# The first feed forward and the layer norms before and after it as one stage

### Which function is being tuned?

```python
def _layernorm(x, axis=-1, eps=1e-05):
    m = jnp.mean(x, axis=axis, keepdims=True)
    v = jnp.var(x, axis=axis, keepdims=True)
    return (x - m) / jnp.sqrt(v + eps)
...
        gate = jnp.einsum('bsd,hd->bsh', x, wg)
        up = jnp.einsum('bsd,hd->bsh', x, wu)
        h = jax.nn.silu(gate) * up
        return jnp.einsum('bsh,dh->bsd', h, wd)
...
    x = _layernorm(x + _L0_attn_ref(x, L0_attn_ln_gamma, L0_attn_ln_beta, L0_attn_w_qkv, L0_attn_w_out), axis=-1)
    x = _layernorm(x + _L0_ffn_ref(x, L0_ffn_w_gate, L0_ffn_w_up, L0_ffn_w_down), axis=-1)
    x = _layernorm(x + _L1_attn_ref(x, ...), axis=-1)
```

### What does the change do?

The three stages become one, and the two barriers between them go. Each group goes through first norm, feed forward and second norm in one software pipeline: while group g+1 is in its hidden part, group g+2 is centred and transposed for the first norm, group g-1 gets its residual and second norm, and group g+3 its first statistics; GpSimd takes the power of group g-1's second norm and then that of group g+2's first. The loops are unrolled in Python. VectorE centres X in place, so the buffer xn and the copy of xn to X on ScalarE are gone from here; the transposed first norm goes to a small buffer F_x of two groups, and only the second norm goes to XT. The numbers of matmuls, transposes, statistics, powers and gated products stay what they were.

```diff
--- before.py
+++ after.py
@@ -151,7 +151,7 @@
         def ln_sems(tag):
             return {k: sem(f"{tag}_{k}") for k in ("var", "rstd", "xn", "copied", "tr", "evac")}
 
-        LN = {tag: ln_sems(tag) for tag in ("ln0", "ln1", "ln2", "ln3")}
+        LN = {tag: ln_sems(tag) for tag in ("ln0", "ln3")}
 
         def ln_walk(eng, ahead, step):
 
@@ -497,71 +497,185 @@
         used[0] = 0
         F_th = carve(HC0 * GTOK).rearrange("p (c t) -> p c t", c=HC0)
         F_h = carve(2 * HC0 * GTOK).rearrange("p (u c t) -> p u c t", u=2, c=HC0)
...
+        F_x = carve(2 * GTOK).rearrange("p (u t) -> p u t", u=2)
+        F_st = carve(2 * GT * 6).rearrange("p (u j s) -> p u j s", u=2, j=GT)
+        F_mv = carve(2 * GT * 2).rearrange("p (u j s) -> p u j s", u=2, j=GT)
+        F_ve = carve(2 * GT).rearrange("p (u j) -> p u j", u=2)
+        F_rstd = carve(2 * GT).rearrange("p (u j) -> p u j", u=2)
+        NG = T // GT
+        (f_gate, f_up, f_th, f_mid, f_h, f_y, f_z, f_chain, f_var1, f_rstd1, f_xn1, f_xT_ps1, f_xT1, f_var2, f_rstd2, f_xn2, f_xT_ps2, f_xT2) = (
+            sem("f_" + x) for x in ("gate", "up", "th", "mid", "h", "y", "z", "chain", "var1", "rstd1", "xn1", "xT_ps1", "xT1", "var2", "rstd2",
+                                    "xn2", "xT_ps2", "xT2"))
+
+        def pair_of(g, c):
+
+            return 2 * ((g + c) % 2)
 
         def f_tensor(pe):
...
+            def turn(g, bank, ready, free, done):
+                pe.wait_ge(ready, g + 1)
+                if g:
+                    pe.wait_ge(free, g)
+                for j in range(GT):
+                    ins = nc.tensor.transpose(ps[:, bank, j * P:(j + 1) * P], X[:, GT * g + j, :], ident[:, :])
+                ins.then_inc(done, 1)
+
+            def hidden(g, c):
+                if c == 0:
+                    pe.wait_ge(f_xT1, g + 1)
+                if HC0 * g + c >= 2:
+                    pe.wait_ge(f_h, HC0 * g + c - 1)
+                pair = pair_of(g, c)
+                nc.tensor.matmul(ps[:, pair, :], wT[:, c, :], F_x[:, g % 2, :], start=True, stop=True).then_inc(f_gate, 1)
+                nc.tensor.matmul(ps[:, pair + 1, :], wT[:, 3 + c, :], F_x[:, g % 2, :], start=True, stop=True).then_inc(f_up, 1)
+
+            def output(g):
                 pe.wait_ge(f_h, HC0 * (g + 1))
...
+                if g >= 2:
+                    pe.wait_ge(f_z, g - 1)
                 for j in range(GT):
                     for c in range(HC0):
...
+                        ins = nc.tensor.matmul(ps[:, 6 + g % 2, j * P:(j + 1) * P], F_h[:, g % 2, c, j * P:(j + 1) * P], wT[:, 6 + c, :],
                                                start=(c == 0), stop=(c == HC0 - 1))
                 ins.then_inc(f_y, 1)
 
...
+            turn(0, 4, f_xn1, f_xT1, f_xT_ps1)
+            for c in range(HC0):
+                hidden(0, c)
+            turn(1, 4, f_xn1, f_xT1, f_xT_ps1)
+            for g in range(NG):
+                if g + 1 < NG:
+                    hidden(g + 1, 0)
+                    hidden(g + 1, 1)
+                if g + 2 < NG:
+                    turn(g + 2, 4, f_xn1, f_xT1, f_xT_ps1)
+                if g + 1 < NG:
+                    hidden(g + 1, 2)
+                if g:
+                    turn(g - 1, 5, f_xn2, f_xT2, f_xT_ps2)
+                output(g)
+            turn(NG - 1, 5, f_xn2, f_xT2, f_xT_ps2)
 
         def f_scalar(act):
...
+            def keep_x(g):
+                act.wait_ge(f_xT_ps1, g + 1)
+                nc.scalar.copy(F_x[:, g % 2, :], ps[:, 4, :]).then_inc(f_xT1, 1)
+
+            def hyperbolic(g, c):
+                act.wait_ge(f_gate, HC0 * g + c + 1)
+                if g:
+                    act.wait_ge(f_h, HC0 * g + c - 2)
+                nc.scalar.activation(F_th[:, c, :], ps[:, pair_of(g, c), :], ACT.Tanh, scale=0.5).then_inc(f_th, 1)
+
+            def keep_result(g):
+                act.wait_ge(f_xT_ps2, g + 1)
+                nc.scalar.copy(XT[:, g * GTOK:g * GTOK + GTOK], ps[:, 5, :]).then_inc(f_xT2, 1)
+
+            keep_x(0)
+            for c in range(HC0):
+                hyperbolic(0, c)
+            keep_x(1)
+            for g in range(NG):
+                if g + 1 < NG:
+                    hyperbolic(g + 1, 0)
+                    hyperbolic(g + 1, 1)
+                if g + 2 < NG:
+                    keep_x(g + 2)
+                if g + 1 < NG:
+                    hyperbolic(g + 1, 2)
+                if g:
+                    keep_result(g - 1)
+            keep_result(NG - 1)
 
         def f_vector(dve, steps):
...
+            chained = [0]
+
+            def after(ins):
+
+                ins.then_inc(f_chain, 1)
+                chained[0] += 1
+                dve.wait_ge(f_chain, chained[0])
+
+            def statistics(g, stats, moments, shifted, done):
+                u = g % 2
+                for j in range(GT):
+                    ins = nc.vector.bn_stats(stats[:, u, j, :], X[:, GT * g + j, :])
+                after(ins)
+                for j in range(GT):
+                    ins = nc.vector.bn_aggr(moments[:, u, j, :], stats[:, u, j, :])
+                after(ins)
+                nc.vector.tensor_scalar(shifted[:, u, :], moments[:, u, :, 1], EPS, None, ALU.add).then_inc(done, 1)
+
+            def centre(g, moments, scale, ready, done):
+                u = g % 2
+                dve.wait_ge(ready, g + 1)
+                for j in range(GT):
+                    x = X[:, GT * g + j, :]
+                    ins = nc.vector.tensor_scalar(x, x, moments[:, u, j, 0:1], scale[:, u, j:j + 1], ALU.subtract, ALU.mult)
+                ins.then_inc(done, 1)
+
+            def first_statistics(g):
+                statistics(g, st, mv, ve, f_var1)
+
+            def first_centre(g):
+                centre(g, mv, rstd, f_rstd1, f_xn1)
+
+            def gated(g, c):
+                k = HC0 * g + c + 1
+                pair = pair_of(g, c)
+                dve.wait_ge(f_th, k)
+                nc.vector.scalar_tensor_tensor(F_th[:, c, :], F_th[:, c, :], 1.0, ps[:, pair, :], ALU.add, ALU.mult).then_inc(f_mid, 1)
+                dve.wait_ge(f_mid, k)
+                dve.wait_ge(f_up, k)
+                nc.vector.scalar_tensor_tensor(F_h[:, g % 2, c, :], F_th[:, c, :], 0.5, ps[:, pair + 1, :], ALU.mult, ALU.mult).then_inc(f_h, 1)
+
+            def residual(g):
                 dve.wait_ge(f_y, g + 1)
...
+                xg = X[:, GT * g:GT * g + GT, :]
+                nc.vector.tensor_tensor(xg, xg, ps[:, 6 + g % 2, :].rearrange("p (j d) -> p j d", j=GT), ALU.add).then_inc(f_z, 1)
+                dve.wait_ge(f_z, g + 1)
+
+            def second_statistics(g):
+                statistics(g, F_st, F_mv, F_ve, f_var2)
+
+            def second_centre(g):
+                centre(g, F_mv, F_rstd, f_rstd2, f_xn2)
+
+            first_statistics(0)
+            first_statistics(1)
+            first_centre(0)
+            first_centre(1)
+            first_statistics(2)
+            for c in range(HC0):
+                gated(0, c)
+            for g in range(NG + 1):
+                if g:
+                    residual(g - 1)
+                    second_statistics(g - 1)
+                if g + 2 < NG:
+                    first_centre(g + 2)
+                if g + 1 < NG:
+                    gated(g + 1, 0)
+                if g:
+                    second_centre(g - 1)
+                if g + 1 < NG:
+                    gated(g + 1, 1)
+                if g + 3 < NG:
+                    first_statistics(g + 3)
+                if g + 1 < NG:
+                    gated(g + 1, 2)
+
+        def f_pool(pool):
+            def power(g, shifted, scale, ready, done):
+                pool.wait_ge(ready, g + 1)
+                nc.gpsimd.tensor_tensor(out=scale[:, g % 2, :], in0=shifted[:, g % 2, :], in1=half[:, 0:GT], op=ALU.pow).then_inc(done, 1)
+
+            for g in range(3):
+                power(g, ve, rstd, f_var1, f_rstd1)
+            for g in range(1, NG + 1):
+                power(g - 1, F_ve, F_rstd, f_var2, f_rstd2)
+                if g + 2 < NG:
+                    power(g + 2, ve, rstd, f_var1, f_rstd1)
 
 
         used[0] = 0
@@ -794,7 +908,7 @@
             sem("e_" + x) for x in ("var", "rstd", "xn", "xnT_ps", "xnT", "gate", "a", "ge", "h", "y", "x2", "x2T_ps", "xs"))
         o_z, o_rstd, o_xn = sem("o_z"), sem("o_rstd"), sem("o_xn")
         e_chain = sem("e_chain")
-        BEFORE = 8
+        BEFORE = 6
         AFTER_A = 2
         NG = T // GT
 
@@ -1604,10 +1718,7 @@
             ln_pool(pool, "ln0")
             barrier(pool)
             barrier(pool)
-            ln_pool(pool, "ln1")
-            barrier(pool)
-            barrier(pool)
-            ln_pool(pool, "ln2")
+            f_pool(pool)
             barrier(pool)
             barrier(pool)
             deep_pool(pool)
@@ -1621,11 +1732,7 @@
             barrier(act)
             a_scalar(act)
             barrier(act)
-            ln_scalar(act, "ln1")
```

(25 more changed lines are left out.)

### Where does the old version spend its time?

One profiled execution on the slowest core, in us unless ns is written; L12 is line 12 of the kernel. 1 busy time (PEld: TensorE's weight loads), 2 busy tenths in 40 slices (PEclk: granted clock), 3 DMA queues, 4 the chain that ended last, 5 costly groups with the idle time before them and its releaser, 6 DMA issues.

```text
span 4630.2 us, 166550 instructions
## 1 busy us (share of the span) xinstructions
PE 4285.4 (93%) x68635; PEld 2983.8 (64%) x68635; DVE 3690.3 (80%) x6994; ACT 3307.1 (71%) x9579; POOL 2155.5 (47%) x914
## 2 busy tenths in 40 slices
PE   5999997767999999999999999999999999999995
PEld 4888874444666666666566665666666666566663
DVE  5777776567999779897799977989779897698975
ACT  3666653336888668887688876888768887688872
POOL 0000001005666446664476644766447674466642
PEclk9999997998999999999999999999999999999997
DMA  1000000002322213232132321223212322132331
GB/s 58 1 2 1 2 8 12 0 2 59 80 75 76 71 43 79 72 80 71 43 78 73 80 71 43 76 75 77 74 41 75 78 75 76 38 76 71 78 82 49
DMA packets 222940, 257.47 MB, mean 56 GB/s; under 512 B 92550, under 2 KB 121248, under 8 KB 221024
## 3 DMA queue, kind: packets, MB, share of 16 engines
q1 hardware_dynamic: 218016, 244.64, 20.2%
q10 hardware_dynamic: 4160, 2.10, 0.2%
HBM read 27.59 MB, written 4.19 MB: 7 GB/s over the span
## 4 chain that ended last, share of the span: by engine, by line
PE 48%; POOL 14%; DVE 10%; issue 9%; ACT 2%; DMA 0%; POOLq 0%; ACTq 0%; DVEq 0%
PE ps L994 15%; PE ps L1089 6%; PE ps L1058 5%; PE ps L1100 5%; POOL arena L939 4%; POOL arena L934 4%; POOL arena L943 3%; PE ps L1032 3%; PE ps L1128 2%; PE ps L1118 2%; PE ps L1119 2%; PE ps L1068 2%; PE ps L1038 2%; DVE arena L1383 2%; DVE arena L1368 2%
## 5 line engine op out<-in xcount | busy, mean ns | idle before, releaser
L1250 ACT ACTIVATE arena<-ps,arena 128x64 f32<-128x64 f32 x3072 | 1197.4, 419 | 303.0 <-DVE arena L1397 302.9
L994 PE MATMUL ps<-Wqkv,XS 128*128 128x512 f32 x2320 | 1190.3, 624 | 22.3 <-ACT arena L1238 11.4
L947 POOL TENSOR_TENSOR arena<-arena 128x1024 f32<-128x1024 f32 x193 | 454.0, 2352 | 893.5 <-DVE arena L1368 893.5
L1250 ACT ACTIVATION_READ_ACCUMULATOR arena<-ps,arena 128x1 f32 x3072 | 674.6, 220 | 0.0
L939 POOL TENSOR_TENSOR arena<-arena,half 128x16 f32<-128x16 f32 x193 | 564.3, 2924 | 70.8 <-ACT arena L1250 33.8
L1089 PEld LDWEIGHTS ps<-arena 64*64 64x64 f32 x24576 | 399.6, 135 | 297.2 <-issue 296.1
L934 POOL TENSOR_TENSOR arena<-arena,half 128x16 f32<-128x16 f32 x194 | 562.6, 2900 | 29.9 <-DVE arena L1377 29.9
L994 PEld LDWEIGHTS ps<-Wqkv,XS 128*128 128x128 f32 x2320 | 377.6, 193 | 263.9 <-issue 221.8
L1374 DVE TENSOR_REDUCE floored<-arena 128x16 f32<-128x1024 f32 x387 | 469.6, 1213 | 43.8 <-ACT arena L1222 43.7
L943 POOL TENSOR_TENSOR arena<-arena 128x1024 f32<-128x1024 f32 x193 | 453.8, 2351 | 96.9 <-DVE arena L1368 96.9
L1222 ACT ACTIVATE arena<-ps 128x1024 f32<-128x1024 f32 x387 | 408.8, 1056 | 97.8 <-PE ps L994 97.5
(11 more groups left out here) (170 smaller groups left out, 7700.2 us busy)
## 6 DMA issues: line engine op xcount, KB each, us to landing
arena<-arena SPq DMA_DIRECT2D x1158, 128.0 KB
arena<-arena SPq DMA_DIRECT2D x770, 64.0 KB, 2.0
Wqkv<-in_L_ffn_Wqkv SPq DMA_DIRECT2D x7, 1536.0 KB, 6.0
XT<-X SPq DMA_DIRECT2D x48, 128.0 KB
XT<-X SPq DMA_DIRECT2D x48, 127.0 KB
Wo<-in_L_ffn_Wo SPq DMA_DIRECT2D x7, 512.0 KB, 4.0
W<-in_L_ffn_W SPq DMA_DIRECT2D x7, 341.0 KB
X<-in_L_attn_x SPq DMA_DIRECT2D x4, 512.0 KB, 6.1
```

The costliest lines, as they stand in the source:

```text
L947: nc.gpsimd.tensor_tensor(out=D_qk[:, 0, :], in0=D_t1[:, 0, :], in1=D_t2[:, 0, :], op=ALU.add).then_inc(d_q, 1)
L994: return nc.tensor.matmul(ps[:, 2 * j + c, :], XS[:, t * P:t * P + P], Wqkv[:, at], start=True, stop=True)
L1250: ins = nc.scalar.activation(D_p[:, 64 * at:64 * at + 64], ps[:, 6 + e, 64 * c:64 * c + 64], ACT.Exp, bias=D_bias[:, at:at + 1], scale=D_r ...
```

### How fast was the old version?

| what | value |
|---|---|
| time, median of 3 executions (lowest to highest) | 4625.67 us (4622.23 to 4631.16) |
| profiled execution: its own time / its span in the trace | 4631.98 us / 4630.2 us |
| busy over the whole span: TensorE, VectorE, ScalarE, GpSimd | 93%, 80%, 71%, 47% |
| ln1: VectorE from its first statistics to its last centring | 691.35 to 713.66 us |
| first feed forward: VectorE from its first gated product to its last residual | 718.52 to 780.82 us |
| ln2: first statistics on VectorE | 780.96 us |
| statistics of a group (L173), aggregation (L177), epsilon (L179) | 0.87, 0.38, 0.17 us |
| power on GpSimd (L201), mean | 1070 ns |
| transposes of one group (L211) in ln2 | 1.12 us |
| gate and up of one chunk (L521, L522) in the feed forward | about 1.72 us |
| output matmuls of one group (L529) in the feed forward | 2.84 us |
| tanh of a chunk (L542), copy to XT (L232), mean | 597, 585 ns |

### Faster or slower?

New time over old: 1.0056, so slower.

The changed kernel takes 4647.17 us (median of 5, 4642.34 to 4649.83); over the kernel before that is a ratio of 1.0056, 95% interval 1.0045 to 1.0067. It is slower by about half a per cent.

A forecast was written before the change was run, and what follows sets the result against it. VectorE was taken to become the joined stage's limit: 86 us of work, 12 of waits for GpSimd, some 5 of fill and 10 at the end, 113 to 115 against about 114; hence 4627 us, 4614 to 4643 in 8 of 10.

The forecast's parts named there:

- that the rest of the kernel stays as it was: Whole kernel: the old stretch of about 114 us becomes 113 to 115, so the total should stay near 4627 us.
- The sum for the edited stretch: Joined stage: VectorE's group work, waits for GpSimd, first fill and serial end sum to 113 to 115 us.
- VectorE's own work per group: Joined stage: 5.5 us for two norms, about 4.4 for six gated passes, 0.8 for the residual; 10.7 us a group.
- That VectorE becomes the limit: Joined stage: VectorE bounds it with 10.7 us of work a group, 86 us for eight groups.
- The wait for GpSimd: Joined stage: two powers in a row keep VectorE waiting about 2.4 us in each of five groups, 12 us.
- the overlap's gain is eaten: Joined stage: new waits, fill and serial end cancel the overlap's gain, leaving 113 to 115 us against about 114.
- That TensorE's loop takes about as long as VectorE's: Joined stage: with the GpSimd wait, TensorE's own loop about ties with VectorE's at 13 us a group.
- The way to the slower side that was named: Joined stage: waiting TensorE falls to a low clock, six groups take 3 us longer each, 4645 us; slower overall 0.25.

### Why was the prediction wrong?

The forecast was no change, 4627 us; measured were 4647 us, slower by a ratio of 1.0056.

- **The step that failed: that the rest of the kernel stays as it was.** The forecast summed only the stretch that the change edits (114 us before, 113 to 115 after) and carried the difference to the total; the effect on all other code it put at nothing, without a reason. The main cause of the measured outcome lies outside it, in the six inner layers. Writing the joined stage out in full moved TensorE's later code by 117 of the 256 instructions of a fetched block. A block boundary that had stood behind about the 45th of the last 128 matmuls of each layer, without a stall, then stood behind the 115th, and in five of six layers the fetch of the block behind it came only after the load of the next layer's 1.5 MB of Wqkv. In these five TensorE stopped there for 2.4 to 3.2 us and went on at the lower of its two clocks. The ends of the six layers, from the start of these matmuls to the transposes of the norm, took 58.9 us in sum instead of 33.4. Moving the changed kernel's later code on to a whole block took these ends back to 33.4 us and the time to 4628.07 us; leaving the code in place and issuing the load later took the time to 4629.00 us; moving TensorE's later code in the kernel before by the same 117 instructions made that kernel 4656.97 us, against its 4620.71 beside these runs.
- **The sum for the edited stretch came near by its total, not by its terms.** Forecast 113 to 115 us, measured 116.5. VectorE's own work per group was put at 10.7 us; with GpSimd's two powers in the other order, where no wait is left in it, a group took 9.74 us. That VectorE becomes the limit held only there and only just (VectorE was busy for 9.32 of these 9.74 us, TensorE for 9.08); in the changed kernel it was busy for 37.05 of 52 us in the middle of the stage, TensorE for 41.03. That errors in both directions came near the sum is luck.
- **The wait for GpSimd was seen but priced too low.** The forecast was about 2.4 us in each of five groups, 12 us. Each wait took 2.10 us, but TensorE, which stood still for 2.08 us with it, went on at the lower clock: the same 45 matmuls of a group kept it busy for 10.88 us at a granted clock of 0.87, and for 9.08 us at 1.00 with GpSimd's two powers in the other order. So the output matmuls came 1.82 us late for VectorE. In the other order both waits went, a group took 9.74 instead of 13.62 us and the stage 96.9 instead of 116.5 us, and the kernel 4633.56 us, with the loss in the layers still in it. So "the overlap's gain is eaten" was right, and the size of both was off: some 18 us of gain, and 20 us that ate it.
- **That TensorE's loop takes about as long as VectorE's** was right: with the wait in place each waits for the other in every group (TensorE 2.08 us, VectorE 1.82), and without it they are busy for 9.08 and 9.32 of 9.74 us.
- **The way to the slower side that was named**, 4645 us by a low clock in the joined stage, was near the measured time by luck. The clock did fall there for a part of each group, as it said (0.87 in the middle of the stage, where the feed forward had 0.95), but that cost 1.8 us a group and not 3, and the whole stage took only 1.9 us more than the three before.

In the two profiled executions the layers differ by 9.3 us where their ends differ by 25.5. About 7 us of the rest come from the same move: in the tile before the last, where TensorE's stall for instructions was 1.2 to 1.7 us before and 0.6 to 0.9 after, the time from that tile's 128 matmuls to those of the last took 78.5 us over the six layers before and 71.6 after. Other places differ singly; the kernel before fell to the lower clock for 10.2 us in its sixth layer, from 4200.3 us on, just behind a stall for instructions of 1.14 us (from 4199.13 us), and the changed one did not. Why this stall was followed by such a spell, and others of the kind were not, stays open. That such spells make part of the spread of 23 us among the 29 executions of the kernel before is likely and not shown.

### What carries over to other kernels?

A change that adds or removes instructions on an engine moves all code behind it on that engine, so compare stage by stage before you judge the stage you edited: a loss in code that nobody touched can come from its position, and padding that moves the code back, or moves the old kernel's code as far, tests that. Where the trace shows stalls by "issue" in a block of short matmuls, look at what the DMA queues do in that moment, and issue large loads away from it; that made the kernel 18 us faster here (4629.00 for 4647.17 us) and needs no padding. And in a pipeline over groups, let each engine serve what is ready first: a power queued behind one whose input was not ready yet cost the joined stage 20 us (116.5 for 96.9), and the kernel some 14 (4647.17 for 4633.56).

### What did the runs show of the hardware?

TensorE stalls for instructions in a way that repeats: the stalls of 0.6 us and more inside blocks of short matmuls in the inner layers lie at one remainder by 256 in each kernel (245 to 247 before, 128 to 130 after). In the kernel before, where none of these 20 stalls stood beside the load of Wqkv, they lasted 0.6 to 1.7 us.

A stall can cost nearly as much again behind it: 2.64 us of standing still in the third layer were followed by matmuls at a granted clock of 0.63, and the layer's end took 4.6 us longer in all. With the load issued later the stall there was 0.72 us, and the clock behind it stayed at 1.00.

One fetch of 256 instructions takes 0.9 to 1.9 us for its packet alone, and from its start to the first matmul behind the stall 2.3 us passed at the end of the third layer, with the load ahead of it and without. The 128 matmuls there, with their weight loads 256 instructions, pass in about 2 us (2742.81 to 2744.81 us before). So a fetch that began 0.32 us behind the first of these matmuls left a stall of 0.72 us, and one that began 2.23 us behind it a stall of 2.64.
